# Later input transfers held back behind the first batch's tables, with the opening's order on three engines changed

### What is the reference?

```python
h = tok(x, W, b, positions, cls_embedding)            # patches @ W + b + pos, class token in front
h = concatenate([h, txt], axis=1)                      # (8, 178, 192)
h = h + attn(layernorm(h), ln_w, W_qk, W_o, wte)
h = h + ffn(layernorm(h), gate_w, Wu, Wg, Wd, ...)     # top 4 of 16 experts, and a shared one

# attn
xn = layernorm(x, ln_w)
avg_wte = mean(wte, axis=0)                            # mean of 50257 rows of 192
Q = xn[:, None] * W_qk[None, :, None, :]
p = softmax(causal(einsum('bhse,bhte->bhst', Q, Q) / sqrt(192)))
out = einsum('bhst,bhte->bhse', p, xn[:, None] - avg_wte) / position
out = out.transpose(0, 2, 1, 3).reshape(8, 178, 12 * 192) @ W_o.T
```

### Which lines change?

Before it issues the second pair of images, the SyncE queue waits for the position and bias tables (`s_pos`) and for the head and norm scales (`s_small`). VectorE takes the statistics of the two tails before it waits for the tables, and scales w2 after the first normalized sequence. TensorE waits for woT at the first projection rather than before the first pair's units. Filler counts go from 6, 8, 4 to 7, 9, 3.

```diff
             sp.dma_start(hin[NIMG - 1:NIMG, :, 0, :], tok_cls[0]...).then_inc(s_text[0], 16)
+            sp.wait_ge(s_pos, 32)
+            sp.wait_ge(s_small, 32)
             sp.dma_start(ximg[:, 1], x[1]).then_inc(s_x[1], 16)
...
             pe.wait_ge(pool_own, 4)
-            keep_awake(6)
+            keep_awake(7)
             pe.wait_ge(s_tokw, 16)
             embed(0)
-            keep_awake(8)
+            keep_awake(9)
             pe.wait_ge(s_const, 1)
...
             def project(i, t, first=0, end=NCH):
                 at, n = COLS[t]
+                if i == 0 and t == 0 and first == 0:
+                    pe.wait_ge(s_wo, 16)
...
             turn_in(0, 0, 0)
-            keep_awake(4)
+            keep_awake(3)
...
-            pe.wait_ge(s_wo, 16)
             for i in range(PAIRS - 1):
                 pair(i, False)
...
             own.mark(dve.tensor_scalar(nnreg[:], nreg[:], -1.0, None, ALU.mult))
-            dve.wait_ge(s_pos, 32)
-            link(dve.tensor_tensor(postab[:], postab[:], tokb[:], ALU.add))
...
             dve.wait_ge(s_text[0], 48)
             variance((1, 3), OPENING[0])
+            dve.wait_ge(s_pos, 32)
+            link(dve.tensor_tensor(postab[:], postab[:], tokb[:], ALU.add))
             dve.wait_ge(s_embps, 1)
             link(first_embed(0))
             variance((0,), OPENING[1])
             dve.wait_ge(s_small, 32)
-            dve.scalar_tensor_tensor(out=w2[:], in0=w2[:], scalar=SCALE, in1=w2[:], ...).then_inc(s_w2, 1)
             link(dve.tensor_scalar(lnw[:], lnw[:], (1.0 + EPS) ** -0.5, None, ALU.mult))
             dve.wait_ge(rstd_ready, 1)
             link(normal(1))
             dve.wait_ge(rstd_ready, 2)
             normal(0).then_inc(z_ready, 1)
+            dve.scalar_tensor_tensor(out=w2[:], in0=w2[:], scalar=SCALE, in1=w2[:], ...).then_inc(s_w2, 1)
```

More of the change, by code:

```diff
@@ L1177, in _ @@
             dve.wait_ge(s_small, 32)
-            dve.scalar_tensor_tensor(out=w2[:], in0=w2[:], scalar=SCALE, in1=w2[:], op0=ALU.mult,
-                                     op1=ALU.mult).then_inc(s_w2, 1)
             link(dve.tensor_scalar(lnw[:], lnw[:], (1.0 + EPS) ** -0.5, None, ALU.mult))
@@ L1184, in _ @@
             normal(0).then_inc(z_ready, 1)
+            dve.scalar_tensor_tensor(out=w2[:], in0=w2[:], scalar=SCALE, in1=w2[:], op0=ALU.mult,
+                                     op1=ALU.mult).then_inc(s_w2, 1)
             first_embed(1).then_inc(s_hin, 1)
```

### Where does the old version spend its time?

The page is one execution under the profiler, slowest core; times in us unless marked ns, Lnnn a source line. Parts: engine busy times, 40 slices in busy tenths (PEclk is TensorE's granted clock), DMA queues, the critical chain, the costliest instruction groups (busy, mean ns, idle before and its releaser), DMA issues.

```text
span 447.0 us, 7182 instructions
## 1 busy us (share of the span) xinstructions
PE 435.8 (97%) x2570; PEld 379.7 (85%) x2570; DVE 278.0 (62%) x924; ACT 187.2 (42%) x565; POOL 68.6 (15%) x93
## 2 busy tenths in 40 slices
PE   8899999999999999999999999999999999999996
PEld 7678769977799776997779999999999999999995
DVE  4778965477654896447958747488553475433433
ACT  1477667255672466724542055543113412112111
POOL 4122121132112312210004213231002000000000
PEclk9899999999999999999989999999999999999999
DMA  7978999999999999997540043221232221322220
GB/s 208 269 267 153 214 212 213 214 212 214 213 213 213 214 212 213 215 212 199 199 140 2 0 145 146 57 67 47 90 82 67 67 67 59 97 65 73 64 42 35
DMA packets 20997, 63.61 MB, mean 142 GB/s; under 512 B 2572, under 2 KB 10836, under 8 KB 20578
## 3 DMA queue, kind: packets, MB, share of 16 engines
q0 software_dynamic: 7552, 39.39, 41.7%
q1 hardware_dynamic: 12546, 22.78, 17.4%
q10 hardware_dynamic: 864, 1.00, 0.8%
HBM read 61.88 MB, written 1.27 MB: 141 GB/s over the span
## 4 chain that ended last, share of the span: by engine, by line
PE 51%; DMA 41%; DVE 3%; SPq 2%; issue 2%; ACT 1%; POOL 1%; DVEq 0%
DMA area_w<-in_L_attn_wte_dram 38%; PE bank L924 15%; PE bank L895 5%; PE bank L894 5%; PE bank L892 5%; PE bank L893 5%; PE bank L891 5%; DMA woT<-in_L_attn_W_o_dram 3%; PE bank L806 3%; PE bank L755 1%; PE bank L918 1%; PE bank L746 1%; SPq L334 1%; PE bank L781 1%; PE bank L780 0%
## 5 line engine op out<-in xcount | busy, mean ns | idle before, releaser
L806 PE MATMUL bank<-woT,area_o 128*128 128x192 f32 (+1 forms) x432 | 72.3, 327 | 0.0
L806 PEld LDWEIGHTS bank<-woT,area_o 128*128 128x128 f32 (+1 forms) x432 | 69.8, 182 | 0.6 <-issue 0.6
L519 ACT ACTIVATE pm<-pm,nmax 128x128 f32<-128x128 f32 x96 | 37.4, 390 | 71.6 <-DVE nmax L1030 71.5
L1127 DVE TENSOR_TENSOR area_b<-area_b,area_w 128x484 f32<-128x484 f32 (+1 forms) x36 | 24.0, 668 | 52.4 <-ACT area_b L592 49.3
L433 POOL DMA_DIRECT2D area_w<-in_L_attn_wte_dram x26 | 31.2, 1216 | 127.3 <-DMA area_w<-in_L_attn_wte_dram 127.3
L592 ACT ACTIVATE area_b<-bank,area_k 128x484 f32<-128x484 f32 (+1 forms) x24 | 15.8, 657 | 59.7 <-PE bank L895 59.7
L755 PE MATMUL bank<-pT,xn 128*128 128x356 f32 x96 | 39.7, 495 | 0.0
L542 ACT ACTIVATE area_b<-xb,w 64x192 f32<-64x192 f32 x96 | 38.1, 444 | 0.8
L891 PE MATMUL bank<-area_w_r,area_o_r 128*128 128x484 f32 (+1 forms) x84 | 37.3, 445 | 0.0
L924 PE MATMUL bank<-area_k,area_b 128*128 128x192 f32 (+1 forms) x192 | 35.3, 326 | 0.0
L1028 DVE CUSTOM_DVE_ANT_0 pm<-bank,cmask 128x128 f32<-128x128 f32 x96 | 23.9, 286 | 14.0 <-PE bank L708 13.9
(11 more groups left out here) (221 smaller groups left out, 919.9 us busy)
## 6 DMA issues: line engine op xcount, KB each, us to landing
area_w<-in_L_attn_wte_dram POOLq DMA_DIRECT2D x28, 1344.0 KB, 12.6
area_w<-gate_rows SPq DMA_DIRECT2D x24, 242.0 KB, 3.2
area_k<-in_experts_dram SPq DMA_DIRECT2D x8, 353.0 KB, 6.1
area_w<-gate_rows SPq DMA_DIRECT2D x12, 228.0 KB, 3.2
area_a<-in_experts_dram SPq DMA_DIRECT2D x6, 353.0 KB, 5.3
area_b<-gate_rows SPq DMA_DIRECT2D x8, 242.0 KB, 3.0
woT<-in_L_attn_W_o_dram SPq DMA_DIRECT2D x1, 1728.0 KB, 14.8
area_o<-in_x_dram SPq DMA_DIRECT2D x4, 384.0 KB, 9.9
```

Of the source, the lines that this page charges most:

```text
L519: act.activation(pm[:, sl, n, :], pm[:, sl, n, :], ACT.Exp, scale=-1.0, bias=nmax[:, sl, n:n + 1], accum_out=psums[:, sl, n:n + 1])
L806: last = pe.matmul(o, oT[:, c, at:at + n], woT[:, c, :], start=(c == 0), stop=(c == NCH - 1))
L1127: dve.tensor_tensor(sil[:, n % 2, 0:w], sil[:, n % 2, 0:w], wbc[m % RING][:, 0:w], ALU.mult).then_inc(weighted, 1)
```

### How long did it take before?

| what | value |
|---|---|
| median of 3 runs | 447.66 us (446.89 to 449.31) |
| profiled execution, its own time | 449.0 us |
| its span, first to last instruction | 447.0 us |
| TensorE busy | 435.8 us (97%) |
| VectorE busy | 278.0 us (62%) |
| ScalarE busy | 187.2 us (42%) |
| mean granted TensorE clock | 0.992 |
| chain of waits | PE 51%, DMA 41% (wte stream 38%, woT 3%) |

### Faster or slower?

New time over old: 0.996, so close to no change.

| what | before | after |
|---|---|---|
| median | 448.34 us (445.56 to 449.81, 22 runs) | 445.98 us (444.03 to 450.15, 22 runs) |
| profiled execution, its own time | 449.0 us | 447.82 us |
| its span | 447.0 us | 445.7 us |
| TensorE busy | 435.8 us | 434.3 us |
| mean granted TensorE clock | 0.992 | 0.996 |

The ratio after to before is 0.996, with a 95% interval of 0.9941 to 0.9979: 1.8 us less (0.9 to 2.6).

A forecast was written before the change was run, and what follows sets the result against it. TensorE, busy for 97% of the span, was taken as the bound, so only its early gaps and later waits could move the end. 2.5 us gained less 0.8 us given back made 1.7 us: 446.0 us, range 444.0 to 448.0 us.

The forecast's parts named there:

- The first sequence 1.2 us earlier: Opening: with tail statistics ahead of the bias-table wait and tables off the second images' queues, first normalized sequence ready 1.2 us earlier.
- One filler less 0.7 us and the woT wait 0.59 us, together 2.5 us of lead: TensorE's opening: one filler product less saves 0.7 us, no woT wait 0.59 us; with the earlier sequence about 2.5 us.
- woT (W_o's transfer) landing near 25.5 instead of 23.8 us, and the delay mostly vanishing at the third chunk: Start of the wte stream: woT lands near 25.5 us, not 23.78; most delay vanishes at the third chunk, behind pair 0's statistics.
- The stream ends where it did, near 207.4 us: End of the wte stream: despite woT's later issue, it was expected to stay near 207.4 us.
- VectorE's wait for the stream's end 3.5 instead of 0.96 us, 1 us more of it absorbed, 0.8 us given back: End of the wte stream: VectorE arrives 2.5 us earlier, waits about 3.5 us; about 1 us more absorbed, some 0.8 us lost.
- The net of 1.7 us, 446.0 us: Whole kernel: 2.5 us gained in the opening less 0.8 us given back at the stream's end, giving 446.0 us.
- The way to the other side, woT 4 us later: Strongest slower case: woT lands 4 us later, stream ends some 3 us later, last pair waits; gain lost, 448.7 us.

### Why was the prediction right in the end, and where its steps missed?

Two words first. The lead is how much earlier than in the kernel before the first score product of a unit starts. rs is the reciprocal square root of the variances, which GpSimd computes and VectorE needs to normalize.

The main cause of the measured outcome: the opening became 3.5 us shorter (without the two waits on the SyncE queue only 1.1 to 1.2 us), and the wte stream, whose last chunk VectorE needs in pair 3, took back all but what the stream itself gained, which is 1.3 us in the profiled execution of the changed kernel. With rs of the last pair moved ahead of the chunk it stood behind and the stream two chunks short (the mean then lacks them) the changed kernel took 0.9903 of the kernel before, and the kernel before with the same edits 0.9986: 3.7 us between the openings when nothing is given back (2.1 to 5.3 us, an estimate from the two intervals), 3.3 us by the two traces, against the 1.8 us measured with the full stream.

- **The first sequence 1.2 us earlier.** Right: the turn started 1.35 us earlier (12.41 against 13.76 us). The prediction named two causes, the statistics moved ahead of the wait for the bias table and the tables freed of the second images. Only the second is shown: without the two waits on the SyncE queue, with the statistics moved all the same, the turn started at 13.70 us, since the norm scales came late. With the two waits (the gate) they landed 5.4 us after their issue, without them 9.0 us. The Trainium skill, "DMA: Bandwidth & Descriptors", section "Issuing engines are not separate DMA queues", says that transfers started by different engines run on the same 16 DMA engines and interleave; the traces agree by these two numbers.
- **One filler less 0.7 us and the woT wait 0.59 us, together 2.5 us of lead.** Too small: 3.45 us at the second scores. The missed term is the clock. Before, TensorE stood 2.04 us, then ran at a granted clock of 0.50 (1.2 GHz) from 15 to 18 us, and four fillers took 2.93 us. After, it stood 1.29 us, the clock stayed at 1.00 (2.4 GHz), and three took 1.24 us, so that the first scores no longer waited for fillers but for VectorE, 0.40 us. The Trainium skill, "TensorE: Matmul & The Clock Gate", section "Part 1: The HAM clock gate (the "warmup" mystery)", describes these two states, the low one behind idle time; the traces agree in that: over the eight traces the clock fell, to 0.50 to 0.56, after idle times of 2.0 to 2.7 us in the opening, and not after those of 0.5 to 1.3 us ahead of the first sequence.
- **woT (W_o's transfer) landing near 25.5 instead of 23.8 us, and the delay mostly vanishing at the third chunk.** Near the mark by luck: it landed at 24.87 us and the issue behind it came at 25.17 us, but in four more traces with the gate this issue came at 23.27 to 24.08 us, as early as before (24.08 us) or earlier. Issued 3 us later, woT landed 10.8 to 12.8 us after its issue, against 14.7 to 15.2 us in the three traces without the gate. In the changed kernel the third chunk came earlier, at 32.16 instead of 33.93 us, since pair 0's statistics were out of its way; it was then held by the landing of an earlier chunk. "The stream ends where it did, near 207.4 us" missed by 1.3 us: the sums started at 206.14 us.
- **VectorE's wait for the stream's end 3.5 instead of 0.96 us, 1 us more of it absorbed, 0.8 us given back.** These terms don't give 0.8 us: 2.5 us more of wait less 1 us is 1.5 us, and the net would be 1.0 us. And nothing more was absorbed: the wait grew by 0.84 us, to 1.80 us, and the lead fell by 0.85 us; with rs moved ahead the wait grew by 1.73 us and the lead fell by 1.74 us. That the amount given back there came out as 0.85 us is luck. The wait was only 1.80 us because the stream ended 1.3 us earlier and the kernel had already lost 1.38 us, a loss the prediction did not have: it took the opening's lead as whole until the end of the stream. In pair 2 VectorE waits for an rs that GpSimd computes behind a chunk's landing, 2.36 us instead of 0.98. With this rs moved one chunk ahead the wait went, the lead of over 3.5 us held through pair 2, and 1.74 us of it was lost at the stream's end instead. The kernel then took 445.58 us (0.995 of the kernel before), and its lead at the last unit was again what the stream gained, 2.41 and 2.42 us: where the lead is lost doesn't matter to the total.
- **The net of 1.7 us, 446.0 us.** The median was 445.98 us and the ratio 0.996, so 1.8 us. That the medians agree to 0.02 us is luck too: the prediction started from a median of 447.66 us over 3 runs, and over 22 runs the kernel before took 448.34 us. In the two profiled executions the net is 1.3 us: 3.55 - 1.38 - 0.85. Against 2.5 - 0.8, two misses offset each other, 1.0 us more of lead and 1.4 us more given back.
- **The way to the other side, woT 4 us later.** It didn't happen. The changed kernel with the woT wait put back ahead of the units is the slower side that was not named: TensorE stood 2.70 us for woT, its clock fell, and the kernel took 449.35 us, 1.0029 of the kernel before. The gate pays only with the later wait.

Open stays the worth of the filler counts and, in time, of the gate alone, and what part of the 1.8 us the clock of single runs holds (last section). With the filler counts of before the kernel took 445.62 us (0.9928 to 0.9995), without the gate 446.4 us (0.9959 to 1.0013), and both intervals meet that of the full change.

### What carries over to other kernels?

Where a stream of transfers runs beside the compute from the start and is needed at one point, time saved ahead of that point counts only as far as the stream also ends earlier: in five traces with the full stream the final lead was the stream's to within 0.03 us. So ask first what starts the stream and what holds its next issue (here woT and pair 0's statistics). Look also for small operations that queue on the issuing engine behind its waits: they tie other engines to the stream's pace long before its end. And a transfer's landing differed by up to 1.9 us between traces with the same order of issues (woT's), so one trace doesn't say what holding it back costs.

### What did the runs show of the hardware?

The clock of the mean's stage differed between executions of the same kind. In pair 3 TensorE runs fifteen products of one column; behind them the granted clock was 0.57 from 224 to 228 us in the changed kernel and 1.00 in the one with the filler counts put back. Changed kernel:

```profile
224.00:228.00 4.00, 4.00 (x18) 3.24 (x20) 2.02 (x6) 1.81 (x6) 0.00 (x0) 0.57 0.72 278
```

Filler counts put back:

```profile
224.00:228.00 4.00, 4.00 (x27) 2.90 (x26) 2.60 (x7) 1.40 (x4) 0.00 (x0) 1.00 0.40 158
```

The lead of the latter grew from 2.29 us to 3.93 us at the projection behind (it starts at 232.03 us, and at 235.96 us in the kernel before), 1.6 us that no edit made. The kernels before and changed both had this dip in their profiled executions (before: 0.78 from 224 to 228 us and 0.80 from 228 to 232 us), so that their 1.3 us of difference doesn't hold it. Over its 22 runs the changed kernel took 445.0 us on average in the 10 whose mean clock was 1.000, 446.5 us in the 6 at 0.996 and 448.1 us in the 5 at 0.992 (one more had 0.994), steps nearly as large as the change itself makes. Of the 43 runs of the kernel before that stand beside the experiments (one more, of 1114 us, left out) 8 had 1.000, 16 had 0.996 and 19 had 0.992, with 446.9, 447.6 and 448.9 us on average. So the changed kernel runs at the full clock more often, and between runs of one mean clock it is 1.9, 1.1 and 0.7 us faster. How much of this comes from the opening, whose clock the change keeps up, and how much from chance in the mean's stage was not separated.
